# Four tiles in the opening of an attention and gate layer, with ten staging slots and new orders

**Profiler page.** The page is one execution under the profiler, slowest core; times in us unless marked ns, Lnnn a source line. Parts: engine busy times, 40 slices in busy tenths (PEclk is TensorE's granted clock), DMA queues, the critical chain, the costliest instruction groups (busy, mean ns, idle before and its releaser), DMA issues.

```text
span 341.5 us, 7898 instructions; the slowest of 8 cores (331.9 to 341.5 us)
## 1 busy us (share of the span) xinstructions
PE 304.1 (89%) x2417; PEld 143.2 (42%) x2456; DVE 237.9 (70%) x387; ACT 191.7 (56%) x370; POOL 107.7 (32%) x101
## 2 busy tenths in 40 slices
PE   0269989996999989999989999999999999999994
PEld 0143434443454434444434444444444444444452
DVE  0684589975568676578846969494948779657756
ACT  1477655556387444634733683756557485955530
POOL 0035699910000533324307303132230500022591
PEclk9999999999899999999999999999999999999999
DMA  5999999299316668395695696574765535735624
GB/s 156 325 333 341 344 313 163 76 163 171 56 33 110 83 192 176 118 207 63 186 150 177 154 195 131 130 156 118 136 146 126 116 106 100 95 65 108 115 88 185
DMA packets 77577, 52.99 MB, mean 155 GB/s; under 512 B 67424, under 2 KB 69728, under 8 KB 77024
## 3 DMA queue, kind: packets, MB, share of 16 engines
q1 hardware_dynamic: 76528, 48.25, 58.8%
q0 software_dynamic: 576, 4.19, 7.6%
...
HBM read 29.92 MB, written 8.39 MB: 112 GB/s over the span
## 4 chain that ended last, share of the span: by engine, by line
PE 52%; DMA 17%; DVE 12%; issue 7%; POOL 3%; ACT 3%; SPq 3%; DVEq 0%; ACTq 0%; POOLq 0%
PE P_A L746 49%; DMA s_bf<-wqk 8%; DMA wqkv_sb<-wv 5%; DVE wmean_sb L508 2%; DMA at_sb<-a_sb 2%; DVE qkn L445 2%; DVE sumsq L434 2%; PE P_C L771 2%; PE P_C L802 1%; DMA kT_sb<-qkn 1%; SPq L313 1%; POOL wqkv_sb L392 1%; DVE negM L471 1%; POOL s_bf L401 1%; DMA PT_sb<-E_sb 1%
## 5 line engine op out<-in xcount | busy, mean ns | idle before, releaser
L746 PE MATMUL P_A<-wqkv_sb,xnT 128*128 128x512 bf16 x742 | 171.4, 382 | 8.5 <-DMA wqkv_sb<-wv 2.9
L746 PEld LDWEIGHTS P_A<-wqkv_sb,xnT 128*128 128x128 bf16 x768 | 73.0, 98 | 93.2 <-issue 10.4
L401 POOL TENSOR_TENSOR s_bf<-s_bf,g_sb 128x512 bf16<-128x512 bf16 x30 | 35.0, 1170 | 191.7 <-DVE s_bf L502 177.0
L434 DVE TENSOR_REDUCE sumsq<-sq_sb 128x8 f32<-128x512 f32 x64 | 43.3, 678 | 32.1 <-ACT sq_sb L590 32.0
L746 PE MATMUL P_A<-wfs_sb,xnT 128*128 128x512 bf16 x249 | 59.9, 387 | 2.7 <-ACT xnT L583 1.2
L746 PE MATMUL P_A<-wproj_sb,at_sb 128*128 128x512 bf16 (+1 forms) x258 | 58.6, 372 | 2.2 <-ACT g_sb L616 0.9
L590 ACT ACTIVATE sq_sb<-P_A 128x512 f32<-128x512 f32 x64 | 37.9, 591 | 30.7 <-PE P_A L746 24.6
L445 DVE TENSOR_TENSOR qkn<-P_A,rstd 128x512 bf16<-128x512 f32 x64 | 43.5, 683 | 8.8 <-PE P_T L755 4.8
L746 PEld LDWEIGHTS P_A<-wproj_sb,at_sb 128*128 128x128 bf16 x264 | 24.9, 98 | 31.1 <-issue 4.2
L609 ACT CAST v_sb<-P_A 128x512 bf16<-128x512 f32 x32 | 18.5, 581 | 34.1 <-PE P_A L746 34.1
L746 PEld LDWEIGHTS P_A<-wfs_sb,xnT 128*128 128x128 bf16 x256 | 24.5, 99 | 31.2 <-issue 4.6
...
## 6 DMA issues: line engine op xcount, KB each, us to landing
...
```

The costliest lines, as they stand in the source:

```text
L401: ins = gpsimd.tensor_tensor(out=s_bf[t % 2][:, c], in0=s_bf[t % 2][:, c], in1=g_sb[t % NG][:, c], op=ALU.mult)
L434: return vector.tensor_reduce(out=sumsq[t % RS][:, i * 8:(i + 1) * 8], in_=sq_sb[slot_sq[(g, t)]][:, :].rearrange("p (h d) -> p h d", d=64 ...
L746: ins = tensor.matmul(out=P_A[bank_a[(n, t)]][:, 0:hi - lo], lhsT=src[:, k * 128:(k + 1) * 128], rhs=w[:, k * 512 + lo:k * 512 + hi], star ...
```

**Starting point.**

| | before |
|---|---|
| time, median of 3 runs | 344.15 us (342.34 to 345.1) |
| the profiled execution: its time | 343.04 us |
| its span, slowest core (core 6) | 341.5 us |
| spans of the 8 cores | 331.9 to 341.5 us |
| TensorE matmul busy | 304.1 us (89%) |
| VectorE busy | 237.9 us (70%) |
| ScalarE busy | 191.7 us (56%) |
| GpSimd busy | 107.7 us (32%) |
| read from HBM / written | 29.92 MB / 8.39 MB |

**Reference program.**

```python
xn = layernorm(x)                                   # rows of 1024
xw = xn.reshape(B * nw, 64, 1024)                   # windows of 64 rows
q, k, v = split(xw @ W_qkv)                         # 16 heads of 64
q, k = layernorm(q) * gamma + beta, layernorm(k) * gamma + beta
attn = softmax(einsum('bqhd,bkhd->bhqk', q * 8 / 64, k))
out = einsum('bhqk,bkhd->bqhd', attn, v) @ W_proj + b_proj
g = silu(einsum('bsi,oi->bso', xn, sign(weight)))
y = x + out * g
```

**Modification.** The buffers of a tile (`R`: xnT, q and v) go from five to four, and those of normalized q and k (`NQ`) from five to four; a third staging slot of its own makes ten slots. The scaling of the head sums (`wm`) moves from GpSimd's list to ScalarE's, where a function for it was there already. GpSimd issues the load of the second half of v where that of the first half was, and that of the first half four subtractions later, both before the projection's. All lists of steps are written anew; those of tiles 8 to 12 stay nearly as they were. Tile 0's x is loaded ahead of the first gate piece. The transpose of k by DMA gets a wait for the staging slot that it writes.

```diff
--- before.py
+++ after.py
@@ -22,10 +22,10 @@
 NX = 6
 NG = 5
-R = 5
+R = 4
 RK = 3
-NQ = 5
-NOWN = 2
+NQ = 4
+NOWN = 3
 NLATE = NOWN + 2
...
 PE_ORDER = """
-xnT.0 f0_0.0 xnT.1 f0_1.0 xnT.2 f0_0.1 xnT.3 f0_1.1 f0_0.2 f0_1.2 f0_2.2 f0_2.1 f0_3.2 f0_0.3 f0_1.3 f0_2.0 f0_3.0
-f0_3.1 f0_2.3 f1_0.1 f0_3.3 f1_0.2 f1_1.2 f1_0.3 f1_1.3 f1_1.1 f1_2.1 xnT.4 f1_2.3 f1_0.0 f1_1.0 f1_3.1 f1_2.0 f1_2.2
-f1_3.2 f0.4 f1_3.3 f1_3.0 f1.4 q0.3 q0.0 q0.2 q0.1 q1.3 q1.0 q1.1 q1.2 qT.0 qT.3 q1.4 q0.4 k1.0 k1.2 qT.1 v0.1 k0.0
-k0.2 k1.1 v0.4 kT.0 k0.4 kT.2 sc.0 k1.3 v1.0 qT.2 qT.4 k0.1 k1.4 sc.2 v1.1 kT.1 v0.0 k0.3 sc.1 kT.4 xnT.5 v0.2 v1.2
-kT.3 av.0 q0.5 sc.3 k1.5 q1.5 p1.0 av.1 p0.0 f1.5 f0.5 av.2 k0.5 v0.5 sc.4 p1.1 p0.1 v1.4 v0.3 p1.2 sc.5 v1.5 p0.2
...
+xnT.0 xnT.1 xnT.2 f0_0.0 f0_0.2 f0_1.0 f0_2.0 f0_3.0 xnT.3 f0_0.1 f0_1.1 f0_2.1 f0_3.1 f0_0.3 f0_1.3 f0_1.2 f0_2.2
+f0_3.2 f1.1 f1.2 f0_2.3 f0_3.3 f1.0 f1.3 q0.3 q0.2 q0.1 q0.0 q1.3 q1.0 q1.1 q1.2 qT.3 k0.0 k0.1 qT.1 v1.3 qT.2 v1.1
+k0.3 k1.0 qT.0 k1.1 v0.1 v0.2 kT.0 v1.0 sc.0 kT.1 k1.3 v0.0 sc.1 xnT.4 k1.2 kT.3 k1.4 q0.4 q1.4 av.1 k0.2 k0.5 v0.5
+av.0 v1.2 kT.2 f0.4 sc.2 v0.3 p1.0 p0.1 k0.4 p0.0 v1.4 av.2 q0.5 sc.3 f0.5 p1.1 p1.2 f1.4 av.3 f1.5 sc.4 v0.4 p0.2
+p0.3 p1.3 q1.5 k1.5 v1.5 v1.6 k1.6 k0.6 q0.6 sc.5 v0.6 f0.6 f1.6 q1.6 av.4 q0.7 av.5 q1.7 k0.7 p1.4 p0.4 p0.5 sc.6
+p1.5 k1.7 v0.7 v1.7 av.6 f0.7 f1.7 q0.8 q1.8 sc.7 k0.8 k1.8 p0.6 p1.6 v0.8 av.7 v1.8 f0.8 f1.8 q0.9 q1.9 sc.8 k0.9
...
 ACT_ORDER = """
-sg.0 lnx.0 rsx.0 xnTe.0 lnx.1 lnx.2 rsx.1 rsx.2 sg.4 lnx.3 rsx.3 sg.1 lnx.4 rsx.4 xnTe.1 sg.5 xnTe.2 sg.2 xnTe.3 sg.3
-si0.2 si0.0 si0.1 sg.6 si0.3 sg.7 xnTe.4 si1.1 si1.2 si0.4 si1.3 si1.0 si1.4 sq0.3 sq0.0 lq0.3 sq0.2 eq0.3 lq0.0 eq0.0
...
+lnx.0 rsx.0 lnx.1 xnTe.0 wm.2 rsx.1 sg.2 lnx.2 rsx.2 sg.3 xnTe.1 sg.0 xnTe.2 sg.1 lnx.3 rsx.3 sg.4 si0.0 sg.7 xnTe.3
+wm.0 sg.5 si0.1 sg.6 si0.2 wm.6 si1.1 wm.3 si1.2 si0.3 wm.1 si1.0 wm.11 si1.3 wm.5 wm.4 sq0.3 wm.7 sq0.2 lq0.3 lq0.2
+eq0.3 eq0.2 sq0.1 wm.10 sq0.0 wm.9 lq0.1 eq0.1 lq0.0 eq0.0 sq1.3 wm.8 sq1.0 lq1.3 eq1.3 wm.12 lq1.0 sq1.1 eq1.0 sq1.2
+wm.15 lq1.1 eq1.1 lq1.2 eq1.2 sk0.0 sk0.1 wm.13 lk0.0 ek0.0 wm.14 vE1.3 lk0.1 ek0.1 vE1.1 sk0.3 lk0.3 sk1.0 ek0.3
+sk1.1 lk1.0 ek1.0 lk1.1 vE0.1 ek1.1 vE0.2 kTe.0 lnx.4 rsx.4 vE1.0 kTe.1 ex0.0 sk1.3 ex1.0 lnx.5 lk1.3 rsx.5 ek1.3
...
 POOL_ORDER = """
-gs.0 wm.0 ws.0 wm.1 ws.1 wm.4 ws.4 wm.3 ws.3 wm.6 ws.6 wm.2 ws.2 wm.13 ws.13 wm.5 ws.5 wm.7 ws.7 dv0.15 wm.11 ws.11
-wm.8 ws.8 wm.15 ws.15 wm.12 ws.12 wm.14 ws.14 wm.10 ws.10 dp1.10 dv1.103 wm.9 ws.9 dp0.9 gm1.0 ga1.0 gm0.0 ga0.0 gm1.1
...
+gs.0 ws.2 ws.0 ws.6 ws.3 ws.1 ws.11 ws.5 ws.4 ws.7 dv1.15 ws.10 ws.9 ws.8 ws.12 dv0.14 ws.15 dp0.15 ws.13 ws.14 dp1.15
+gm1.0 ga1.0 gm0.1 ga0.1 gm0.0 ga0.0 gm1.1 gm1.2 ga1.1 ga1.2 gm0.2 ga0.2 gm0.3 gm1.3 ga0.3 ga1.3 gm1.4 ga1.4 gm0.4
...
 SP_ORDER = """
-stf.0 x.0 x.1 x.2 stf.4 x.3 x.4 stf.1 stq.0 stf.5 stf.2 stf.3 stq.1 stq.4 stf.6 stq.3 stf.7 stq.6 stq.2 stq.13 stq.7
-stq.5 stq.11 stq.8 stq.14 x.5 stq.15 stq.12 stq.10 stq.9 c.1 dP.0 dv.1 dv.0 dP.1 dP.2 da.0 dv.2 dP.3 da.1 dq.5 y.0
...
+x.0 x.1 stq.2 x.2 stf.2 stf.3 stf.0 x.3 stf.1 stf.4 stf.7 stq.0 stf.5 stf.6 stq.6 stq.3 stq.1 stq.11 stq.5 stq.4 stq.7
+stq.9 stq.10 stq.14 stq.8 stq.12 stq.15 stq.13 c.1 x.4 x.5 dv.1 dP.0 dv.0 dP.1 dx.5 da.1 dq.4 da.0 dv.2 dv.3 dP.2 dk.4
...
@@ -336,6 +336,8 @@
                     back = R if h == 'q' else RK
                     if t >= back:
                         sync.wait_ge(done_t, CT[('sc', t - back)])
+                    if h == 'k':
+                        wait_unstaged(sync, 'kT', t)
                     dst = qT_sb[t % R] if h == 'q' else kT_sb[t % RK]
                     sync.dma_start_transpose(out=dst[:, :].rearrange("p (c j) -> p c j", j=128),
```

More of the change, by code:

```diff
@@ L47 @@
[L47 to L51, removed]
@@ L52 @@
-q0.15 k1.15 v1.15 q1.15 sc.14 v1.14 v0.15 p0.12 f0.14 av.13 p1.11 av.14 p1.12 sc.15 f1.14 p0.13 p0.14 PT.15 p1.14
-av.15 p1.13 f1.15 aT.15 f0.15 p3.15 p0.15 p2.15
+xnT.0 xnT.1 xnT.2 f0_0.0 f0_0.2 f0_1.0 f0_2.0 f0_3.0 xnT.3 f0_0.1 f0_1.1 f0_2.1 f0_3.1 f0_0.3 f0_1.3 f0_1.2 f0_2.2
+f0_3.2 f1.1 f1.2 f0_2.3 f0_3.3 f1.0 f1.3 q0.3 q0.2 q0.1 q0.0 q1.3 q1.0 q1.1 q1.2 qT.3 k0.0 k0.1 qT.1 v1.3 qT.2 v1.1
+k0.3 k1.0 qT.0 k1.1 v0.1 v0.2 kT.0 v1.0 sc.0 kT.1 k1.3 v0.0 sc.1 xnT.4 k1.2 kT.3 k1.4 q0.4 q1.4 av.1 k0.2 k0.5 v0.5
@@ new lines @@
+av.0 v1.2 kT.2 f0.4 sc.2 v0.3 p1.0 p0.1 k0.4 p0.0 v1.4 av.2 q0.5 sc.3 f0.5 p1.1 p1.2 f1.4 av.3 f1.5 sc.4 v0.4 p0.2
+p0.3 p1.3 q1.5 k1.5 v1.5 v1.6 k1.6 k0.6 q0.6 sc.5 v0.6 f0.6 f1.6 q1.6 av.4 q0.7 av.5 q1.7 k0.7 p1.4 p0.4 p0.5 sc.6
+p1.5 k1.7 v0.7 v1.7 av.6 f0.7 f1.7 q0.8 q1.8 sc.7 k0.8 k1.8 p0.6 p1.6 v0.8 av.7 v1.8 f0.8 f1.8 q0.9 q1.9 sc.8 k0.9
+k1.9 p0.7 p1.7 v0.9 av.8 v1.9 f0.9 f1.9 q0.10 q1.10 sc.9 k0.10 k1.10 p0.8 p1.8 v0.10 av.9 v1.10 f0.10 f1.10 q0.11
+q1.11 sc.10 k0.11 k1.11 p0.9 p1.9 v0.11 av.10 v1.11 f0.11 f1.11 q0.12 q1.12 sc.11 k0.12 k1.12 p0.10 p1.10 v0.12 av.11
@@ L54 @@
+v1.12 f0.12 f1.12 q0.13 q1.13 sc.12 k0.13 k1.13 v0.13 p1.11 f1.13 q1.14 v1.14 p0.11 k1.14 sc.13 k0.14 q0.14 q1.15
+v0.15 av.12 k0.15 v1.13 q0.15 sc.14 v0.14 p0.12 k1.15 av.13 p1.12 f0.15 av.14 v1.15 f1.14 p0.13 sc.15 p1.14 f0.14
+p0.14 PT.15 f0.13 av.15 p1.13 aT.15 f1.15 p0.15 p3.15 p2.15
 """
 ACT_ORDER = """
-sg.0 lnx.0 rsx.0 xnTe.0 lnx.1 lnx.2 rsx.1 rsx.2 sg.4 lnx.3 rsx.3 sg.1 lnx.4 rsx.4 xnTe.1 sg.5 xnTe.2 sg.2 xnTe.3 sg.3
-si0.2 si0.0 si0.1 sg.6 si0.3 sg.7 xnTe.4 si1.1 si1.2 si0.4 si1.3 si1.0 si1.4 sq0.3 sq0.0 lq0.3 sq0.2 eq0.3 lq0.0 eq0.0
@@ L60 @@
[L60 to L74, removed]
@@ L75 @@
-lq0.14 eq0.14 sk0.15 lk0.15 sq0.15 ek0.15 lq0.15 sk1.15 eq0.15 vE1.15 lk1.15 ek1.15 sq1.15 ex0.14 vE1.14 ex1.14 lq1.15
-eq1.15 vE0.15 si0.14 ex0.15 ex1.15 si1.14 PTe.15 si1.15 aTe.15 si0.15
+lnx.0 rsx.0 lnx.1 xnTe.0 wm.2 rsx.1 sg.2 lnx.2 rsx.2 sg.3 xnTe.1 sg.0 xnTe.2 sg.1 lnx.3 rsx.3 sg.4 si0.0 sg.7 xnTe.3
+wm.0 sg.5 si0.1 sg.6 si0.2 wm.6 si1.1 wm.3 si1.2 si0.3 wm.1 si1.0 wm.11 si1.3 wm.5 wm.4 sq0.3 wm.7 sq0.2 lq0.3 lq0.2
+eq0.3 eq0.2 sq0.1 wm.10 sq0.0 wm.9 lq0.1 eq0.1 lq0.0 eq0.0 sq1.3 wm.8 sq1.0 lq1.3 eq1.3 wm.12 lq1.0 sq1.1 eq1.0 sq1.2
@@ new lines @@
+wm.15 lq1.1 eq1.1 lq1.2 eq1.2 sk0.0 sk0.1 wm.13 lk0.0 ek0.0 wm.14 vE1.3 lk0.1 ek0.1 vE1.1 sk0.3 lk0.3 sk1.0 ek0.3
+sk1.1 lk1.0 ek1.0 lk1.1 vE0.1 ek1.1 vE0.2 kTe.0 lnx.4 rsx.4 vE1.0 kTe.1 ex0.0 sk1.3 ex1.0 lnx.5 lk1.3 rsx.5 ek1.3
+vE0.0 xnTe.4 ex1.1 ex0.1 kTe.3 sk1.2 sk1.4 lk1.2 ek1.2 lk1.4 sq0.4 ek1.4 sq1.4 lq0.4 eq0.4 lq1.4 eq1.4 sk0.2 sk0.5
+lk0.2 ek0.2 lk0.5 vE0.5 ek0.5 vE1.2 kTe.2 si0.4 ex1.2 vE0.3 ex0.2 sk0.4 lk0.4 ek0.4 vE1.4 sq0.5 ex1.3 lq0.5 eq0.5
+ex0.3 si0.5 si1.4 si1.5 vE0.4 ex0.4 lnx.6 ex1.4 rsx.6 sq1.5 lq1.5 sk1.5 eq1.5 lk1.5 vE1.5 ek1.5 vE1.6 sk1.6 lnx.7
@@ new lines @@
+rsx.7 sk0.6 lk1.6 ek1.6 lk0.6 sq0.6 ek0.6 vE0.6 ex0.5 lq0.6 eq0.6 ex1.5 si0.6 si1.6 sq1.6 lnx.8 sq0.7 lq1.6 rsx.8
+eq1.6 sq1.7 lq0.7 eq0.7 lq1.7 sk0.7 eq1.7 lk0.7 ek0.7 ex0.6 ex1.6 sk1.7 lk1.7 vE0.7 ek1.7 vE1.7 si0.7 si1.7 lnx.9
+sq0.8 rsx.9 sq1.8 lq0.8 eq0.8 ex0.7 lq1.8 eq1.8 sk0.8 ex1.7 sk1.8 lk0.8 ek0.8 lk1.8 ek1.8 vE0.8 vE1.8 si0.8 si1.8
+lnx.10 sq0.9 rsx.10 sq1.9 lq0.9 eq0.9 ex0.8 lq1.9 eq1.9 sk0.9 ex1.8 sk1.9 lk0.9 ek0.9 lk1.9 ek1.9 vE0.9 vE1.9 si0.9
+si1.9 lnx.11 sq0.10 rsx.11 sq1.10 lq0.10 eq0.10 ex0.9 lq1.10 eq1.10 sk0.10 ex1.9 sk1.10 lk0.10 ek0.10 lk1.10 ek1.10
@@ new lines @@
+vE0.10 vE1.10 si0.10 si1.10 lnx.12 sq0.11 rsx.12 sq1.11 lq0.11 eq0.11 ex0.10 lq1.11 eq1.11 sk0.11 ex1.10 sk1.11 lk0.11
+ek0.11 lk1.11 ek1.11 vE0.11 vE1.11 si0.11 si1.11 lnx.13 sq0.12 rsx.13 sq1.12 lq0.12 eq0.12 ex0.11 lq1.12 eq1.12 sk0.12
+ex1.11 sk1.12 lk0.12 ek0.12 lk1.12 ek1.12 vE0.12 vE1.12 si0.12 si1.12 lnx.14 sq0.13 rsx.14 sq1.13 lq0.13 eq0.13 ex0.12
+lq1.13 eq1.13 sk0.13 ex1.12 sk1.13 lk0.13 ek0.13 vE0.13 lk1.13 ek1.13 si1.13 sq1.14 lnx.15 lq1.14 rsx.15 eq1.14 vE1.14
+sk1.14 ex1.13 ex0.13 sk0.14 lk1.14 ek1.14 sq0.14 lk0.14 ek0.14 lq0.14 sq1.15 eq0.14 lq1.15 vE0.15 eq1.15 sk0.15 lk0.15
@@ L77 @@
+vE1.13 ek0.15 sq0.15 ex1.14 lq0.15 eq0.15 vE0.14 ex0.14 sk1.15 lk1.15 ek1.15 si0.15 vE1.15 si1.14 ex0.15 ex1.15 si0.14
+PTe.15 si0.13 aTe.15 si1.15
 """
 DVE_ORDER = """
-bn.0 agg.0 bn.1 xn.0 bn.2 agg.1 agg.2 bn.3 xn.2 agg.3 bn.4 xn.1 agg.4 wr.0 xn.3 xn.4 wr.1 wr.4 wr.3 wr.6 wr.2 wr.13
-wr.7 wr.5 wr.11 rq0.3 wr.8 rq0.0 wr.14 mq0.3 mq0.0 rq0.2 rq0.1 wr.15 mq0.2 rq1.3 mq0.1 rq1.0 wr.12 rq1.1 mq1.0 mq1.3
-rq1.2 mq1.1 qTe.3 wr.10 mq1.2 rq1.4 wr.9 rq0.4 qTe.0 mq1.4 rk1.0 mq0.4 qTe.1 rk1.2 mk1.0 mk1.2 bn.5 rk0.0 agg.5 rk0.2
@@ L84 @@
[L84 to L92, removed]
+bn.0 agg.0 bn.1 xn.0 agg.1 wr.2 bn.2 agg.2 xn.1 xn.2 bn.3 agg.3 xn.3 wr.0 wr.6 wr.3 wr.1 wr.11 wr.5 wr.4 wr.7 rq0.3
@@ new lines @@
+wr.9 rq0.2 wr.10 mq0.3 mq0.2 rq0.1 rq0.0 wr.8 mq0.0 mq0.1 rq1.3 wr.12 rq1.0 mq1.3 wr.15 mq1.0 rq1.1 rq1.2 qTe.3 mq1.1
+wr.13 rk0.0 mq1.2 wr.14 mk0.0 rk0.1 qTe.2 qTe.1 mk0.1 rk0.3 qTe.0 mk0.3 rk1.0 rk1.1 mk1.0 bn.4 mk1.1 agg.4 bn.5 mx0.0
+agg.5 mx1.0 xn.4 sm0.0 rk1.3 sm1.0 mx1.1 mk1.3 mx0.1 rcp.0 xn.5 sm1.1 sm0.1 rcp.1 rk1.2 rk1.4 mk1.2 rq0.4 mk1.4 aE0.1
```

(39 more changed lines are left out.)

**Predicted.** The prediction took the kernel's start to be bound by loads until about 55 us, then by what they feed. It summed 344.15 - 2.9 (idle) - 1.2 (slow clock) - 1 (end) + 1.5 (v wait) = 340.5 us, range 335 to 346.

**Effect.** The kernel now needs 3.5% more time.

The changed kernel takes 355.39 us (median of 4 runs, 353.89 to 356.23), beside 344.62 us for the kernel before on the same chip: a ratio of 1.0354, 95% interval 1.0314 to 1.0393. It is slower, and the time lies outside the forecast range.

A forecast was written before the change was run, and what follows sets the result against it.

The forecast's parts named there:

- four tiles give TensorE less to do before it needs v: First block: with four tiles TensorE asks for v at about 57 us; 1 to 2 us of waiting may return, summed as +1.5.
- 18 dense groups before v in place of 29: First block: the count of dense groups TensorE has before needing v, given as the reason for 1 to 2 us of waiting.
- The load of v, issued near 46 us and landing at 57 to 60: First block: the first v load's forecast times, against TensorE asking for v at about 57 us; 1 to 2 us of waiting.
- The terms 2.9 + 1.2 us for the wait at 84 us: Stretch 80:90 us: issuing v loads earlier removes TensorE's wait, saving 2.9 us idle and 1.2 us of slow clock.
- The end: End of the kernel, TensorE busy 16.38 us of 22: its re-ordered steps gain perhaps 1 us.
- The opening: TensorE busy 2.02 us of 10:20: little gain, as tile 0's x comes sooner but the first sign piece is seventh.
- The strongest other way: Rival: the shorter first block runs out of weights at the q groups and at v, 3 us each; time 347 us.

**Why the prediction was wrong.**

**Main cause.** The changed kernel is 3.5% slower because x of tiles 4 and 5 is loaded too late. The new list of SyncE puts them behind the load of the bias, which waits 20 us (41.8 to 62.2 us) for the last subtraction in its buffer; once issued, x of tile 4 takes 22.2 us beside the loads of v and of the projection's weights; and VectorE, which works its list in order, stands 13.0 us at the statistics of tile 4 with a k multiplication of tile 1 and the score maxima of tile 0 behind it. TensorE then loses 11.55 us, and 1.8 us more (16 matmuls in 5.41 us in place of 3.62) at the clock of 1.2 GHz that it has after the idle time. With only the two x loads moved in front of the bias, the ratio to the kernel before went from 1.0354 to 1.0037. With x of tile 4 alone moved it was 1.0222, since tile 5's statistics stood in the same place of VectorE's list.

**The step that failed: "four tiles give TensorE less to do before it needs v", priced at 1.5 us.** The prediction followed one supply only, the v weights, through the new block. By taking tile 4 out of the opening the change also moved tile 4's x, from seventh in SyncE's list to behind all pieces of the weights and the bias, and the wait for that load had no term in the sum; it measured 11.55 + 1.8 = 13.4 us of TensorE's time. All of it could be read ahead of the result: SyncE's list has `c.1 x.4 x.5` in that order, the bias has a wait for its slot, and VectorE's list has `bn.4` before `mk1.1`. The same bias load was issued at 58.3 us in the kernel before, so the wait could even be sized.

**The count behind that step, 18 dense groups before v in place of 29, compared two different halves of v.** By the lists, 18 groups precede the first v group after the change where 22 did before; the 29 are those ahead of the first group with the half that came late, and after the change 23 precede the half issued second. The block is shorter, but by four to six groups and not by eleven.

**The load of v, issued near 46 us and landing at 57 to 60: right.** After the change it was issued at 47.3 us and landed 11.8 us later, at 59.1 us. TensorE's first v group ran at 59.4 us on the slowest core, with no wait for v; one other core waited 0.6 us.

**The terms 2.9 + 1.2 us for the wait at 84 us: not found again as a gain.** In the profiled execution of the kernel before, only two of the eight cores wait for v (3.2 and 2.9 us), the slowest among them, and only the slowest has the slow clock there (0.83 from 80 to 90 us, where the other with its 3.2 us of waiting has 1.00). With the x loads put right, two other cores wait for v (2.0 and 2.1 us, with a granted clock of 0.83 from 60 to 70 us): the first v load, now with x in flight beside it, lands 13.0 to 14.6 us after its issue on the eight cores, against 9.2 to 12.2 in the changed kernel. The wait for the transposed attention output is 0.9 to 3.1 us on the eight cores, 0.8 to 1.6 before. So with the late x taken away the change as a whole is worth nothing: 1.0037, at best 1.0002, against 0.989 forecast (340.5 of 344.15).

**The end, forecast to give 1 us, cost more than 1 us.** From the start of tile 12's exponentials to the last instruction the eight cores took 62.4 to 62.9 us before, and 64.0 to 64.4 us with the two x loads put right. The stretch from tile 8's exponentials to tile 12's, whose order nearly stayed, fell from 74.9 to 75.9 us to 73.0 to 73.5 us, and tile 8's began 2.5 us later in the median of the cores (199.9 us in place of 197.4). These are one execution each, on two chips: they show time lost in the first 200 us and at the end, and no run takes apart which steps cost it there.

**The opening, expected to gain little: it gained nothing.** TensorE is busy 20.9 us of the first 40 before and 20.0 after on core 6. Its first dense matmul came at 16.3 us before and at 20.9 after. (The first sign piece that ScalarE works on is fifth in the new queue, not seventh.)

**The strongest other way, 347 us by running out of weights at q and v: the right side, the wrong supply.** The block did run out, of statistics and not of weights.

**The price of the late load was more than its place in the queue.** With the loads of the projection's weights held back until tile 4's x had landed, the two late loads of x landed 5.7 to 10.1 us after their issue on the eight cores in place of 18.5 to 23.1, from the same late place in the queue. The Trainium skill (DMA: Bandwidth & Descriptors, Issuing engines are not separate DMA queues) says that transfers started by SyncE, ScalarE or GpSimd run on the same 16 DMA engines and interleave; the traces agree, as x, which SyncE issues, landed in half the time (9.5 and 10.1 us in place of 19.2 and 19.8 on one core) once two loads that GpSimd issues were gone from beside it. But the kernel was still 1.5% slower than before. On its slowest core the held weights met the transposes by DMA instead: two of them took 10.6 and 11.9 us to land in place of 3.2 to 3.3, and TensorE waited 6.1 us.
